# Last attention stage: three kinds of transposes and one PSUM copy moved within the unit

## The edit

`t_max` moves from behind half 0 to ahead of the products of its step 3. `out_copy` moves on ScalarE from behind the exponentials of half 1, step 0 to behind those of half 0, step 3, right after the copy of the maxima. `t_out` moves from behind step 2 of half 1 to ahead of its step 1, and `out_add` on VectorE from behind the maxima of step 2 to behind those of step 1. `t_ctx` and `t_q` move from behind half 1 to ahead of its last b product. The instructions themselves, their number and the buffers stay the same.

```diff
@@ c_scalar, batch
                             if tp == 0 and h == 3 and not (last and g == G - 1):
                                 maxima(b, g, (g + 1) % 2)
-                            if tp == 1 and h == 0 and not (first and g == 0):
+                            if tp == 0 and h == 3 and not (first and g == 0):
                                 out_copy(b, g - 1)
@@ c_tensor, batch
+                            if (tp, h) == (0, 3) and not (last and g == G - 1):
+                                t_max(b, g, u + 1, (g + 1) % 2)
+                            if (tp, h) == (1, 1) and not (first and g == 0):
+                                t_out(b, g - 1)
                             if h % 2 == 0:
                                 b_slot(n, g, tp, h, 0, last and g >= G - 2)
                                 ahead_a(0)
@@
                                 ahead_a(0)
                                 b_slot(n, g, tp, h, 0, last and g >= G - 2)
                                 ahead_a(1)
+                                if tp == 1 and h == 3 and not last:
+                                    if g == 0:
+                                        t_ctx(b, b + 1)
+                                    if 1 <= g <= R:
+                                        t_q(b, b + 1, g - 1)
                                 b_slot(n, g, tp, h, 1, last and g >= G - 2)
@@
-                            if tp == 0 and h == 3 and not (last and g == G - 1):
-                                t_max(b, g, u + 1, (g + 1) % 2)
-                            if tp == 1 and h == 2 and not (first and g == 0):
-                                t_out(b, g - 1)
-                            if tp == 1 and h == 3 and not last:
-                                if g == 0:
-                                    t_ctx(b, b + 1)
-                                if 1 <= g <= R:
-                                    t_q(b, b + 1, g - 1)
@@ c_vector, batch
-                            if tp == 1 and h == 2 and not (first and g == 0):
+                            if tp == 1 and h == 1 and not (first and g == 0):
                                 out_add(b, g - 1)
```

## The computation

```python
def _L1_xattn_ref(q, k, v):          # q = layernorm(x), k = v = ctx
    NUM_Q_HEADS = 32; NUM_KV_HEADS = 8
    B, S, E = q.shape                # 4, 512, 512
    qh = q.reshape(B, S, KV, G, D).transpose(0, 2, 3, 1, 4)
    kh = k.reshape(B, S, KV, D).transpose(0, 2, 1, 3)
    scores = einsum('bkgsd,bktd->bkgst', qh, kh) / sqrt(16)
    weights = softmax(scores, axis=-1)
    out = einsum('bkgst,bktd->bkgsd', weights, vh)
x = x + tanh(g_xattn[1]) * out
```

## Where the time went without the edit

| what | value |
|---|---|
| median of 3 runs | 1727.37 us (1724.05 to 1732.05) |
| the profiled execution, its own time | 1732.87 us |
| its span in the trace | 1731.1 us |
| mean granted TensorE clock of the span | 0.933 |
| TensorE matmuls busy | 1487.6 us, 86% |
| VectorE busy | 1210.2 us, 70% |
| ScalarE busy | 748.2 us, 43% |
| GpSimd busy | 552.1 us, 32% |
| the changed stage, first a product to last `t_out` | 737.1 to 1181.7 us |

### One profiled run, no edit

The page is one execution under the profiler, slowest core; times in us unless marked ns, Lnnn a source line. Parts: engine busy times, 40 slices in busy tenths (PEclk is TensorE's granted clock), DMA queues, the critical chain, the costliest instruction groups (busy, mean ns, idle before and its releaser), DMA issues.

```text
span 1731.1 us, 24170 instructions
## 1 busy us (share of the span) xinstructions
PE 1487.6 (86%) x8146; PEld 712.6 (41%) x8146; DVE 1210.2 (70%) x2090; ACT 748.2 (43%) x1348; POOL 552.1 (32%) x528
## 2 busy tenths in 40 slices
PE   3378787881899999379999999999899999999998
PEld 1144444541555655213323233223444445444544
DVE  6897666537788898599888787865655564565555
ACT  4554444122445554337767777773222222212221
POOL 2423222200566666584000000001332332333322
PEclk7588898996899999679999999999999999999999
DMA  4311212113456654464200202127000000000000
GB/s 150 100 61 52 63 63 63 38 37 113 136 187 188 187 181 154 132 165 81 49 15 12 52 0 48 32 39 133 1 0 0 24 0 0 24 0 0 24 12 12
DMA packets 114811, 113.79 MB, mean 66 GB/s; under 512 B 59416, under 2 KB 87320, under 8 KB 114720
## 3 DMA queue, kind: packets, MB, share of 16 engines
q1 hardware_dynamic: 106448, 89.64, 19.2%
q0 software_dynamic: 5680, 18.62, 3.8%
q10 hardware_dynamic: 2592, 4.39, 0.7%
HBM read 59.26 MB, written 31.20 MB: 52 GB/s over the span
## 4 chain that ended last, share of the span: by engine, by line
PE 68%; DVE 17%; issue 6%; ACT 4%; DMA 3%; POOL 2%; SPq 1%; DVEq 0%; ACTq 0%; POOLq 0%
PE PS L2149 17%; PE PS L938 12%; PE PS L2172 9%; PE PS L953 8%; PE PS L1598 6%; PE PS L1587 5%; PE PS L1575 4%; DVE WORK L1734 3%; PE PS L2162 2%; ACT BIG L1493 1%; PE PS L928 1%; PE PS L946 1%; DMA WORK<-in_L_ffn_sw_dram 1%; DVE WORK L656 1%; DVE WORK L181 1%
## 5 line engine op out<-in xcount | busy, mean ns | idle before, releaser
L1734 DVE TENSOR_REDUCE WORK<-PS 128x2 f32<-128x1024 f32 x256 | 304.4, 1218 | 59.9 <-PE PS L1575 53.3
L2149 PE MATMUL PS<-BIG 128*128 128x512 f16 x1536 | 340.1, 382 | 3.5 <-issue 2.1
L1493 ACT ACTIVATE BIG<-PS 128x512 f32<-128x512 f32 x512 | 278.2, 599 | 92.0 <-PE PS L1587 86.5
L2149 PEld LDWEIGHTS PS<-BIG 128*128 128x128 f16 x1536 | 151.0, 98 | 183.9 <-issue 6.8
L1575 PE MATMUL PS<-BIG 128*128 128x512 f16 x512 | 186.6, 395 | 22.7 <-DVE WORK L1734 12.8
L1587 PE MATMUL PS<-BIG 128*128 128x512 f16 x512 | 195.0, 388 | 4.8 <-ACT BIG L1493 1.2
L938 PE MATMUL PS<-BIG,WORK 128*128 (+1 forms) x1128 | 180.1, 317 | 14.6 <-DVE WORK L973 9.6
L2172 PE MATMUL PS<-BIG 128*128 128x512 f16 x768 | 173.8, 379 | 1.8 <-DVE BIG L2244 1.8
L2075 ACT ACTIVATE WORK<-PS 128x512 f32<-128x512 f32 x64 | 38.1, 597 | 299.1 <-PE PS L2149 299.1
L938 PEld LDWEIGHTS PS<-BIG,WORK 128*128 128x128 f16 x1128 | 109.6, 99 | 79.6 <-issue 22.4
L1598 PE MATMUL PS<-BIG 128*32 128x512 f32 x1024 | 136.5, 605 | 6.4 <-ACT BIG L1493 2.4
(11 more groups left out here) (253 smaller groups left out, 2240.3 us busy)
## 6 DMA issues: line engine op xcount, KB each, us to landing
wdq_scratch<-WORK SPq DMA_DIRECT2D x48, 256.0 KB, 2.3
WORK<-in_L_ffn_w_dram SPq DMA_DIRECT2D x32, 352.0 KB, 3.5
y_scratch<-WORK SPq DMA_DIRECT2D x39, 256.0 KB, 2.0
BIG<-BIG SPq DMA_DIRECT2D x96, 64.0 KB, 2.3
X<-in_x_dram SPq DMA_DIRECT2D x4, 1024.0 KB, 9.1
WORK<-in_L_ffn_w_dram SPq DMA_DIRECT2D x16, 256.0 KB, 2.7
WORK<-in_L_ffn_gate_w_dram SPq DMA_DIRECT2D x16, 256.0 KB, 3.3
WORK<-in_L_ffn_up_w_dram SPq DMA_DIRECT2D x16, 256.0 KB, 3.2
```

Of the source, the lines that this page charges most:

```text
L1493: nc.scalar.activation(PB[:, tp, 2 * h + j, :], src, ACT.Exp, scale=SOFT_SCALE).then_inc(exp_ok, 1)
L1734: v.tensor_reduce(MXU[:, g % 2, c:c + 2], APAIR[h % 2], AX_X, ALU.max, negate=True).then_inc(max_ok, 1)
L2149: ins = nc.tensor.matmul(bank[b], fxT[:, p, a, k * P:(k + 1) * P], w[:, c, l, k, :], start=(i == 0), stop=(i == 3 * KD - 1))
```

## A guess before measuring

TensorE was taken to bound the stage, losing slots to ScalarE waits and turns. Gains of 8.0, 4.8, 5.1 and 3.7 sum to 21.6 us: 1727.4 - 21.6 = 1705.8 us, range 1699 to 1719.

## Measured

The kernel now needs 1.0% less time.

| | kernel before | changed kernel |
|---|---|---|
| median of 5 runs each | 1729.87 us (1724.05 to 1732.82) | 1711.93 us (1708.98 to 1714.25) |
| ratio, 95% interval | | 0.9897 (0.9872 to 0.9923) |
| the profiled execution, its span | 1732.87, 1731.1 | 1711.93, 1710.1 |

What follows compares the result with a forecast made beforehand.

Steps and rivals of the forecast that it cites:

- The sum of waits: TensorE's b products waiting for exponentials: 212 times, 114 us in all, taken as an upper bound, not the loss.
- The walk of a unit: Batch 1 unit with a turn of queries, quarter by quarter: 12.38 us, 0.88 less than 13.26.
- The added wait: In Q3, TensorE waits for half 1's exponentials, queued on ScalarE behind `out_copy`, which needs `pv`; spare time 0.08.
- rival 4: Slower: `out_copy` waits for `pv` at the head of ScalarE's queue and starves the b products; 1744 us, chance 0.03.
- Idle ScalarE before line 1483: Listed sign of the forecast being wrong: ScalarE idles ahead of that source line; no size given.
- rival 2: VectorE takes over: in Q4 two maxima and `out_add`, 3.46 at most against 2.88 or 3.31; 1711 us, chance 0.05.
- The sum: Gains over 32 units: loop batches 8.0 and 4.8, batch 0 5.1, batch 3 3.7; 21.6 us in all.
- Unit 7's maxima: Their SP-queue DMA lands at 19.5, needed at 19.86: spare 0.37; if missed, 0.4 in each of two batches.
- A wait for a DMA at the head of unit 7: Listed sign of the forecast being wrong: a DMA wait where unit 7 starts.
- The stall at the head of unit 6: TensorE's 1.3 us stall for group 0, whose 24 DMAs stand behind the maxima's in unit 5: stays, shifted.
- The row statistics: VectorE's four row statistics in unit g = 1: gain taken at 0.5 in loop batches, 0.3 in batch 3.
- The moments: VectorE's moments hold unit g = 7 of batch 0: gain taken at only 0.3 us.

Runs made afterwards that it cites:

- one part alone: Only `t_ctx` and `t_q` moved ahead of the last b product, against the kernel before: 1744.7 us against 1732.6, ratio 1.007 (1.005 to 1.009).

## Looking back

### Why the prediction was right, and where it was off

**What bounds the stage** held. TensorE's lost slots at step 1 of each half were the thing to win, and all of it was read from starts, not from busy time. The sum of waits with which the prediction opened would have misled: it was called an upper bound there, and after the change, from 770 to 1150, it is larger than the 114.3 us before.

```profile
PEld PS L1587 <- ACT BIG L1493: 129.8, 226, 2.0
```

**The walk of a unit** was right to 0.01: 12.38 worked out, 12.39 measured. Its quarters: 2.88, 2.94, 3.25, 3.31 against 2.88, 2.94, 3.30, 3.27. Units without queries 11.95 against 11.97 in batch 3 and 12.01 in the loop batches. In Q3, `t_out` starts at 0.88 as it should, but the next product follows after 0.47 rather than 0.43; in Q4 most of the 0.06 that I had added for `t_q` didn't appear: the 0.49 of the kernel before belonged to its place behind `pv`.

**The added wait.** `out_copy` was said to start 1.13 after the start of `pv`: `pv` at 908.34, copy at 909.48, 1.14. In the batches that are written out, the next work on ScalarE followed the copy of the maxima after 0.39 before the change, yet `out_copy` follows it after 0.49 there too, with `pv` named as the releaser. So `pv` and not the maxima sets it, by 0.1 or less. This is the wait behind rival 4, and it costs nothing here. "Idle ScalarE before line 1483", one of the signs of being wrong, is there with 0.24 us; it was a poorly chosen sign, since the walk's own 0.48 from a copy of 0.25 to the next work holds 0.23 of it. The Trainium skill (page "TensorE: Matmul & The Clock Gate", section "Architectural detail: the array is 16× 32×32, not 1× 128×128") states that ScalarE's queue is strictly first in, first out. The kernel with the copy put back agrees: a copy whose data were there at 908.36 waited until 909.70 behind two exponentials, although ScalarE idled in between.

**VectorE** (rival 2) didn't take over: `t_q` had 0.37 to spare by the walk, 0.45 in the trace. The edit that secures this, `out_add` one step earlier, looks like an aside in the diff. Without it the kernel is slower than before.

**The sum.** 21.6 worked out, 21.0 between the two profiled spans; of these 19.8 lie between the first and last copy of the maxima. Of the other 1.2, 0.8 lie ahead of the first copy, in work that the change doesn't touch. The terms that were mis-sized cancel in part:

- *Unit 7's maxima.* Forecast: spare 0.37, a loss of at most 0.4. Measured: waits of 1.07 in batch 0 and 0.42 in batch 1. "A wait for a DMA at the head of unit 7" was a sign of being wrong, and it came. Its size hangs on single issues of the SP queue: the 24 take 15.6 us where each takes 0.5 to 0.7 (batch 2, no such wait), 16.0 in batch 1, where one takes 0.98, and 16.8 in batch 0, where one takes 1.83 (at 837.80). Both of these start beside a load of program code (see below).
- *The stall at the head of unit 6* was said to stay. It isn't there after. I had taken one late DMA in batch 1 for the pattern; units 5 and 6 of batches 0 and 2 had no such stall before either. The last DMA of group 0, issued at 947.37, landed after 3.7 us, where such DMAs take 2.0 in the median. Without the stall this stretch gained 1.9 (13.94 to 12.01) where 0.8 was forecast. And since the spare of 0.37 rested on it, it was too large: without the stall unit 7 needs its maxima some 1.3 earlier.
- *The row statistics.* The units 0 and 1 of batch 1 together gained 0.4 (27.42 to 27.02), of batch 2 1.1, where 1.4 was forecast; the unit 1 of batch 3 gained nothing (12.58 to 12.65), where 0.3 was forecast.
- *The moments* at the end of batch 0, forecast 0.3: 16.49 to 15.42, 1.1. At the end of batch 1, forecast 0.8 like its neighbours: 13.89 to 13.68, 0.2. Why these two differ stays open.

SP in batch 1, before, around the last DMA of group 0:

```profile
947.37 0.62 SPq L1338 DMA_DIRECT2D BIG<-BIG  x1
...
948.71 1.66 SPq L1338 DMA_DIRECT2D BIG<-BIG  x1
```

The late DMA goes with a load of program code. At 948.69 the trace of the DMAs has a 16 KB packet of kind `instruction` on queue q8, and the issue at 948.71 takes 1.66 instead of 0.62. This recurs: in the 13 traces of this document, all 45 layout issues longer than 0.9 us start within 0.4 us of such a packet. After the change the packet comes at 939.73, when the last DMA of group 0 is already issued (938.04), and delays later ones. The kernels with only the maxima or only the queries moved have the late DMA of group 0 too (3.4 and 3.5 us), the latter with a stall of 1.15; three traces of the changed kernel have neither. So some 1.2 of the 19.8 us hang on where a load of code falls, which no step of the prediction foresaw. For the prediction that is luck; without it the stage gains 18.6.

Unit 7 in batch 1, after: ScalarE, TensorE, SP, TensorE; and last TensorE in batch 0.

```profile
933.77 0.25 ACT L1477 ACTIVATE WORK<-PS 16x128 f16<-16x128 f32 x1
...
940.54 0.38 PE L1575 MATMUL PS<-BIG 128*128 128x512 f16 x1
...
950.91 0.59 SPq L1344 DMA_DIRECT2D BIG<-WORK  x1
...
952.81 0.39 PE L1587 MATMUL PS<-BIG 128*128 128x512 f16 x1 [0.42 <-DMA BIG<-WORK]
```

```profile
848.69 0.39 PE L1587 MATMUL PS<-BIG 128*128 128x512 f16 x1 [1.07 <-DMA BIG<-WORK]
```

The a product comes 6.77 behind the copy of the maxima (8.13 before), the DMA of the next maxima 17.14 behind it (17.79 before). A queue that was just quick enough has become the bound in one unit of a batch, as the work beside it got faster.

**The number.** 1705.8 was forecast and 1711.9 measured, inside the range of 1699 to 1719. Of the 6 us, 2.5 are the base: it was the median of three runs, 1727.4, and five gave 1729.9; the later sets have 1732.6, 1733.4 and 1732.1. The other 3.6 are the gain, 17.9 in this set instead of 21.6; the repetitions gave 19.2 and 24.1, so the time alone can't tell how much of them is the mechanism's. The traces can: the stage gained 19.8, or 18.6 without that stall. As a ratio, 0.9875 was forecast and 0.990, 0.988 and 0.985 were measured. The profiled execution's 1732.87, which the prediction set aside as 5.5 above the median, was the better guide to the later sets.

### What to carry to other kernels

Where an engine waits at a fixed point for another, put its unrelated small work there. Here such moves worked only as a set: the order of the queues on the other engines has to follow, or the stall only changes its name (one part alone made the kernel 12 us slower). One unit walked with distances between starts, the releases across engines included, gave the new unit to 0.01 us; over the whole stage 21.6 was forecast and 19.8 measured, as the special units were only guessed. A stall that stands in one batch alone is no pattern yet: compare the same place in the others, and look what else the DMA engines carry at that moment. After a gain, look at what ran just in time beside it: here a queue of 24 DMAs.

### What the runs showed of the hardware

- A copy on ScalarE can start 0.08 after the end that the trace shows for a block of fp32 matmuls (908.34 and 1.06, then 909.48); the same held at the end of the stage before. For the sums of this case the modelled ends of matmuls were good enough.
- Four fp32 transposes of 128x128 take 0.43 us between fp16 products (`t_q`, 914.17 to the product at 914.60), and 0.49 where they follow a `pv` block (908.19 to 908.68 in the kernel with the queries put back), by the same instructions. `t_out`, four of the same size, takes 0.47 between fp16 products (910.22 to 910.69); why it isn't 0.43 wasn't shown.
- A DMA issue of the layout takes the SP queue 0.5 to 0.7 us as a rule, and 1.0 to 1.9 beside a load of program code: in the 13 traces all 45 issues longer than 0.9 us start within 0.4 us of a 16 KB packet of kind `instruction` on queue q8 (837.80 beside 837.77 in the changed kernel, 948.71 beside 948.69 in the kernel before). Such loads fall into the layout's issues of the batches 0 and 1, and never into those of batch 2, the second pass of the loop. Why the issue waits wasn't shown.
